# Row maxima into the operand by two transfers instead of eight, maxima four tiles ahead, sums transposed first, and no dummy products at the entry

### What is the reference?

```
x = x + 0.5 * ffn(layernorm(x));  x = x + attn(layernorm(x));  x = x + 0.5 * ffn(layernorm(x))

def ffn(x):    return (silu(x @ wg.T) * (x @ wu.T)) @ wd.T          # 384 hidden, int weights / 127
def attn(x):
    q, k, v = x @ Wq, x @ Wk, x @ Wv          # 16 query heads, 8 key heads, 8 wide
    scores  = einsum('bsnd,btnd->bnst', q4, k4) / sqrt(8)          # two query heads share a key head
    a_dot   = einsum('bnst,btnd->bsnd', softmax(scores), v4)
    a_mem   = (elu(q) @ memory) / (elu(q) @ memory_norm)           # by query group
    w       = sigmoid(memory_weight)
    return a_dot * (1 - w) + a_mem * w
```

### What was edited?

The transpose of the maxima's parts becomes four transposes, one for each quadrant of 32 partitions, whose results lie side by side on 32 partitions; so one transfer for each query head suffices in place of four. Maxima are taken four tiles ahead instead of three, and the transpose moves from the seventh step of a pair to its sixth. In a pair's second step the sums are transposed ahead of the first maximum instead of behind it. The sixteen dummy products at the entry to attention, and the tile that they read, are gone.

```diff
-LEAD = 3
+LEAD = 4
-MLOADS = GROUP * BLOCKS
+MLOADS = GROUP
-        m_rows = sb("m_rows", [P, GROUP, SQ])
+        m_rows = sb("m_rows", [SQ, GROUP, P])
-        warm = sb("warm", [P, 512], bf16)
...
                 for g in range(GROUP):
-                    rows = q_op[HALF * g + MAXROW:HALF * g + MAXROW + MPARTS, slot, :].bitcast(f32).rearrange(
-                        "a (t b i) -> a t b i", b=BLOCKS, i=SQ)
-                    for b in range(BLOCKS):
-                        sp.dma_start(rows[:, :, b, :], m_rows[SQ * b:SQ * b + SQ, g, :]).then_inc(m_in, 16)
+                    rows = q_op[HALF * g + MAXROW:HALF * g + MAXROW + MPARTS, slot, :].bitcast(f32)
+                    sp.dma_start(rows.rearrange("a (t s) -> a t s", t=TILES), m_rows[:, g, :]).then_inc(m_in, 16)
...
-            pool.memset(warm[:, :], 1.0)
...
-                dve.transpose(m_rows[:, :, :].rearrange("p g i -> p (g i)"),
-                              m_parts[:, :, :, :].rearrange("p g a t -> p (g a t)")).then_inc(m_turned, 1)
+                for b in range(BLOCKS):
+                    i = dve.transpose(m_rows[:, :, SQ * b:SQ * b + SQ],
+                                      m_parts[SQ * b:SQ * b + SQ, :, :, :].rearrange("p g a t -> p g (a t)"))
+                i.then_inc(m_turned, 1)
...
+                        if i == 1 and not (first and u == 0):
+                            turn_sums(J - 1, (u - 1) % 2)
                         if maxima:
                             row_maxima(J + n, (u + n) % 2, st, [0])
-                        if i == 1 and not (first and u == 0):
-                            turn_sums(J - 1, (u - 1) % 2)
                         if i == 2 and not (first and u == 0):
                             reciprocals(J - 1, (u - 1) % 2)
-                        if i == 6 and not (last and u == SLOTS - 1):
+                        if i == 5 and not (last and u == SLOTS - 1):
                             turn_max(J + 1)
...
-            def keep_busy(n):
-
-                for _ in range(n):
-                    mm(pv_b[:, :], ident_b[:, :], warm[:, :], start=True, stop=True)
...
-            keep_busy(16)
```

### What did one profiled run look like?

One profiled execution on the slowest core, in us unless ns is written; L12 is line 12 of the kernel. 1 busy time (PEld: TensorE's weight loads), 2 busy tenths in 40 slices (PEclk: granted clock), 3 DMA queues, 4 the chain that ended last, 5 costly groups with the idle time before them and its releaser, 6 DMA issues.

```text
span 1098.6 us, 17146 instructions
## 1 busy us (share of the span) xinstructions
PE 930.2 (85%) x5035; PEld 395.1 (36%) x5036; DVE 764.1 (70%) x996; ACT 629.9 (57%) x1251; POOL 155.1 (14%) x530
## 2 busy tenths in 40 slices
PE   7999888878888788888888888888888888888998
PEld 5666533333332233333233332333233332322465
DVE  4777776676776777777767777776777767773365
ACT  3655316566665666666666656665566655667542
POOL 5333210000000000000000000000000101112130
PEclk8999868898888998888889888988898878899999
DMA  3243200000000000000000000000000000000011
GB/s 85 68 131 90 96 20 19 17 23 20 23 22 17 23 23 22 19 20 21 20 18 21 22 20 19 21 21 20 20 21 20 20 20 21 2 2 2 10 29 38
DMA packets 32082, 31.60 MB, mean 29 GB/s; under 512 B 11824, under 2 KB 24880, under 8 KB 32048
## 3 DMA queue, kind: packets, MB, share of 16 engines
q1 hardware_dynamic: 31360, 30.59, 9.3%
q10 hardware_dynamic: 688, 0.59, 0.2%
HBM read 21.73 MB, written 8.39 MB: 27 GB/s over the span
## 4 chain that ended last, share of the span: by engine, by line
PE 62%; SPq 12%; issue 8%; ACT 7%; DMA 5%; DVE 5%; DVEq 0%; POOL 0%; ACTq 0%
PE bank L973 21%; PE bank L961 20%; SPq L329 12%; ACT probs L596 6%; DMA q_op<-m_rows 5%; PE wide L926 4%; PE wide L861 4%; PE bank L872 4%; PE wide L862 4%; DVE o_s L763 2%; DVE m_neg L742 2%; PE bank L897 1%; PE bank L886 1%; PE bank L887 1%; DVE m_rows L755 1%
## 5 line engine op out<-in xcount | busy, mean ns | idle before, releaser
L742 DVE TENSOR_REDUCE m_neg<-wide 128x1 f32<-128x1024 f32 x512 | 607.0, 1213 | 239.3 <-PE wide L926 232.9
L596 ACT ACTIVATE probs<-bank 128x512 f32<-128x512 f32 x1024 | 533.6, 601 | 357.8 <-PE bank L961 357.5
L961 PE MATMUL bank<-q_op,k_op 64*128 64x512 f32 x1024 | 414.1, 496 | 114.6 <-DMA q_op<-m_rows 95.4
L926 PE MATMUL wide<-k_op,q_op 60*128 60x512 f32 x1024 | 438.5, 515 | 5.7 <-DVE m_neg L742 5.6
L961 PEld LDWEIGHTS bank<-q_op,k_op 64*128 64x128 f32 x1024 | 191.3, 209 | 462.7 <-ACT probs L596 271.2
L973 PE MATMUL bank<-probs,v 128*32 128x512 f32 x2048 | 311.6, 684 | 33.1 <-DVE o_s L763 30.1
L926 PEld LDWEIGHTS wide<-k_op,q_op 60*128 60x128 f32 x1024 | 191.5, 212 | 38.6 <-DVE m_neg L742 23.2
L973 PEld LDWEIGHTS bank<-probs,v 128*32 128x32 f32 x2048 | 43.0, 113 | 112.2 <-ACT probs L596 90.8
L659 DVE SCALAR_TENSOR_TENSOR gated<-th,wide 128x512 f32<-128x512 f32 x48 | 32.6, 679 | 50.6 <-ACT th L544 50.3
L444 POOL COPY v<-v_all 128x72 f32 (+1 forms) x32 | 8.1, 253 | 371.6 <-PE bank L973 371.6
L544 ACT ACTIVATE th<-wide 128x512 f32<-128x512 f32 x48 | 28.6, 595 | 47.0 <-PE wide L862 46.9
(11 more groups left out here) (87 smaller groups left out, 410.2 us busy)
## 6 DMA issues: line engine op xcount, KB each, us to landing
q_op<-q_spill SPq DMA_DIRECT2D x64, 128.0 KB
k_op<-k_spill SPq DMA_DIRECT2D x128, 64.0 KB
q_spill<-q_p SPq DMA_DIRECT2D x8, 512.0 KB, 3.7
q_op<-m_rows SPq DMA_DIRECT2D x256, 4.0 KB
x_n<-x SPq DMA_DIRECT2D x8, 256.0 KB, 3.0
x_r<-x SPq DMA_DIRECT2D x8, 256.0 KB, 3.4
k_spill<-k_p SPq DMA_DIRECT2D x8, 256.0 KB, 4.1
out<-out_c SPq DMA_DIRECT2D x8, 256.0 KB, 2.3
```

The costliest lines, as they stand in the source:

```text
L596: act.activation(probs[:, i % 2, g, 4 * half:4 * half + 4, :].rearrange("p t s -> p (t s)"), t_b[(4 * i + q) % 3][:, :], ACT.Exp, scale=SM ...
L742: dve.tensor_reduce(m_neg[:, par, g, st:st + 1], wide[g][:, :], AX.X, ALU.max, negate=True).then_inc(a_used, 1)
L926: i = mm(wide[g][:, 512 * half:512 * half + 512], q_op[rows, slot, P * st:P * st + P], k_op[rows, slot, 512 * half:512 * half + 512], star ...
L961: mm(t_b[idx % 3][:, :], k_op[rows, u, P * i:P * i + P], q_op[rows, u, 512 * half:512 * half + 512], start=True, stop=True).then_inc(t_rea ...
```

### What were the times without the change?

| | before |
|---|---|
| time, median of 3 runs (lowest to highest) | 1099.62 us (1099.53 to 1100.23) |
| the profiled execution: its own time; its span | 1100.62 us; 1098.6 us |
| busy: TensorE matmul, VectorE, ScalarE, GpSimd | 930.2, 764.1, 629.9, 155.1 us |
| mean granted TensorE clock | 0.885 |
| transpose of the sums, L763 | 22.6 us in 32, 706 ns each |
| transpose of the maxima's parts, L755 | 32, 233 ns each in the median |

### Did it help?

Change in run time: -15.6%.

| | before | after |
|---|---|---|
| median (lowest to highest) | 1099.57 us (1094.69 to 1100.23) | 926.43 us (926.07 to 928.19) |
| span of the profiled execution | 1098.6 us | 924.3 us |
| mean granted clock | 0.885 | 0.979 |
| mean pair, over 28 pairs | 27.35 us | 21.67 us |

The ratio is 0.8437, with a 95% interval of 0.841 to 0.8463: 173 us less. The mean pair is the distance of the first from the last of 29 starts of the transfers of the maxima's rows, over 28: (944.92 - 179.02) / 28 before, (779.61 - 172.94) / 28 after.

What follows compares the result with a forecast made beforehand. TensorE, in program order, was taken to bound the attention stage. Saving 30 x 6.1 = 184 us would give 916 us; VectorE giving back 18 us made the forecast 934 us, between 910 and 975.

Steps and rivals of the forecast that it cites:

- The wait for the maxima's rows, 95 us in 30, goes: Attention stage, TensorE: the 95.4 us in 30 waits, about 3.2 us a pair, vanishes, with almost 3 us to spare.
- Most of the wait for the transposed sums, 30 us in 28, goes: Attention stage, TensorE: most of 30.1 us in 28 waits goes, as VectorE transposes the sums ahead of a maximum.
- With no gap of 3 us the clock stays full: Attention stage, TensorE: the granted clock no longer falls from 1.00 to 0.50; steps of 3.44 and 5.14 us return to 2.61.
- VectorE gives back 0.6 us a pair, 18 us in all: Attention stage, VectorE: the 0.7 us sums' transpose and three added small ones overfill two steps, costing perhaps 0.6 us a pair.
- half clock throughout and 1,115 us: Attention stage, TensorE: clock stays at 0.50, eight steps of 3.44 us, about 1,115 us; chance of any slower result 0.04.
- a clock that still falls once a pair and 985 us: Attention stage, TensorE: clock still falls once a pair, about 60 us of the gain stay away; no chance of its own.

### Why was the prediction right?

What was forecast, with what the runs showed:

- **The wait for the maxima's rows, 95 us in 30, goes.** It went whole. Two issues now end 4 us ahead of the step that needs the rows; eight in a row had ended 1.26 us ahead of TensorE's restart. Less those 1.26 us for the landing, some 3 us of room are left, as forecast; this is an estimate from the two traces. Two parts of the change each suffice: with only the lead of four tiles and the earlier step undone the kernel took 925.4 us, with only the eight transfers and the single transpose put back 923.8 us, against 926.4. Not both are needed, which the prediction did not say.
- **Most of the wait for the transposed sums, 30 us in 28, goes.** It went, and the order alone did it: with the sums behind the first maximum again the kernel took 962.3 us, 36 us more, and waited 33.4 us for them. The prediction's reason for this was right.
- **With no gap of 3 us the clock stays full.** The mean granted clock rose from 0.885 to 0.979, and is 1.00 throughout the pairs. This term was tested by itself, in one run: with fourteen dummy products filling the same wait in the kernel before, and the wait for the sums kept, 56 us went. So the steps behind the gap were slow because TensorE had idled, not because the next pair's loads were in flight: those run in the filled kernel too, with a DMA share of 0.27 at clock 1.00, and with one of 0.24 at clock 1.00 in the kernel after. The Trainium skill's page "TensorE: Matmul & The Clock Gate", section "HAM oscillation — how this bites in real kernels", describes the same pattern, a wait for a transfer between bursts after which each burst begins at the lower clock. The trace agrees: in the kernel before each of the 30 waits for the rows was followed within some 5 us by a stretch of half clock, and in the kernel after, without these waits, the pairs have none.
- **VectorE gives back 0.6 us a pair, 18 us in all, through the sums' transpose and three added small ones.** This step was off in its parts (and VectorE is busy for 2.35 us of a plain step, not the 2.36 that the prediction took). The pair gives back 21.67 - 8 x 2.61 = 0.8 us. The step with the four transposes is 0.5 us longer; the step with the sums' transpose takes its plain 2.61 us; and 0.3 us falls in a pair's first step, where the second score waits 0.45 us for ScalarE's exponentials. That wait stood in no term of the prediction. The code offers a reason: the scores rotate over three banks and a pair has 32, so at the border of two pairs the second score takes a bank that was used two scores before and not three. This was not tried. The four transposes cost as much as four large ones: in the median 233 ns for 32x64 and 235 ns for 128x64 (the 233 ns in the table of the kernel before are the shortest of its 32, not their median). The page "VectorE: DVE Perf Modes" of the Trainium skill, section "The TRN2 errata — SBUF-src ops pay a fixed extra latency per instruction", says that many small tiles each pay a fixed latency that one large tile pays once. The trace fits it but is no clean test: 64 columns from SBUF took 233 ns, and the sums' transpose of 512 columns, which reads PSUM, took 706 ns, three times as long for eight times the columns.
- **934 us, against 926.4 measured.** The gain per pair was taken from one pair of 27.01 us; the mean pair was 27.35, and fell by 5.68. The pairs before were not alike: the steps of 3.44 and 5.14 us that the prediction quotes belong to the next pair, one of 29.8 us (322.37 to 352.14). 30 x 5.68 = 170 us. The rest is the entry, for which the sum had no term: the first score starts at 155.19 us instead of 159.43, 4 us sooner. With the sixteen dummies put back it starts at 158.81, and the kernel takes 930.1 us, though that difference is within the uncertainty.
- **The rivals: half clock throughout and 1,115 us, or a clock that still falls once a pair and 985 us.** Neither came about. The entry does run at half clock without the dummies, but the clock is 1.00 from 165 us on, through all pairs.

The main cause of the outcome is two waits of TensorE and the half clock that followed the longer one. From 27.35 us a pair, about 2.0 went with the clock (27.35 to 25.34 with the gap filled), 3.2 with the wait for the rows and 1.1 with that for the sums, and 0.8 came back. That makes 5.5 of the 5.68; the 2.0 are a low figure, since the filled kernel still had half clock behind the wait for the sums in 7 of 30 pairs. The parts are not independent: the sums' order alone took 60 us off the kernel before (1039.8 us), 30 of wait and some 30 of clock, since without the wait for the sums TensorE had half clock for 133 us and not 212.

### What carries over to other kernels?

Price a gap on TensorE by the gap and by the slow steps behind it: filling the gap with dummies, all waits kept, measures the second term by itself, here at least 56 us beside 95. Where several small transfers in a row feed the critical engine, count their issues (0.68 us each here); fewer transfers or an earlier start may do equally well, and the cheaper one is enough. On an engine that two consumers share, put the short operation that another engine waits for ahead of the long one: here it moved 36 us.

### What was not expected of the hardware?

What a gap of about 1.1 us on TensorE does depended on what stood around it. In the kernel after with the sums transposed behind the first maximum again (962.3 us) such a gap in every pair left the clock at 1.00 from 200 to 780 us. In the kernel before with the longer wait filled by dummies (1041.4 us) the clock, full until then, fell to 0.50 behind the same gap in 7 of 30 pairs; what sets these seven apart, no run here shows. In the kernel before, shortly behind a gap of 3.2 us, it went with a longer recovery: 212 us of half clock in all, and in 6 of 30 pairs three products with the values of 1.93 us in a row. With only the order of the sums changed there it was 133 us, and never more than one product of 1.93 us. The order of the sums was therefore worth 60 us while the long gap was there, and 36 us without it.
